# A new order inside the rounds of the retention layers, and an uneven spread of the experts' pieces

### What is the reference?

```python
xn = _layernorm(x)
x = x + _L1_attn_ref(xn, ...) + _L1_ffn_ref(xn, ...)

# _L1_attn_ref: four retention layers, 8 heads of 16
for i in range(4):
    Yr = _retention(_layer_norm(X), Wq[i], Wk[i], Wv[i], Wg[i], Wo[i], gn_s[i], gn_b[i], Dm, cos, sin) + X
    X = gelu(_layer_norm(Yr) @ W1[i]) @ W2[i] + Yr
# _retention: Q, K rotated; att = Q K^T * Dm (causal decay); Y = att V, normalised per head;
#             (silu(x @ Wg) * Y) @ Wo

# _L1_ffn_ref: gate, top 2 of 8 experts, and a shared expert
for e in range(8):
    out = out + comb[:, e:e + 1] * (silu(xf @ wg[e].T) * (xf @ wu[e].T) @ w_down[e].T)
out = out + silu(xf @ sg_gate.T) * (xf @ sg_up.T) @ sg_down.T
```

### Which lines change?

The queues of all four engines in a round are written in a new order; `project` is split in two calls; the masks run in the order 2, 0, 1, 3, and the waits that count them follow (`masked`); the group norm's root is one instruction of 16 values in place of two of 8; the additions and the statistics behind them are separate steps; the last sum and store of each sequence become `finish`. The new `PLAN` has 0 to 3 pieces in a slot and 3 to 9 in a round; of the 98 pieces rounds 15, 16 and 17 get 7, 5 and 4. In the diff, lines taken out of the four `round(h)` are left out: the old order stands in the kernel above.

```diff
--- before.py
+++ after.py
@@ -95,15 +95,28 @@
 SLOTS = 8
+MASK_ORDER = [2, 0, 1, 3]
 PLAN = [
-    0, 1, 1, 1, 1, 1, 1, 0,
-] + 3 * [
-    1, 1, 0, 1, 1, 1, 1, 0,
-] + 13 * [
-    1, 1, 0, 1, 1, 1, 1, 0,
-] + [
-    1, 0, 0, 0, 0, 0, 0, 0,
-    0, 0, 0, 0, 0, 0, 0, 0,
+    1, 1, 2, 0, 1, 0, 3, 1,
+    2, 0, 0, 1, 1, 2, 0, 0,
+    0, 1, 1, 0, 0, 0, 2, 0,
+    2, 0, 0, 1, 1, 0, 1, 1,
+    1, 0, 1, 0, 0, 0, 2, 0,
+    0, 1, 1, 0, 0, 1, 1, 0,
+    1, 1, 1, 0, 1, 1, 0, 1,
+    1, 1, 0, 1, 1, 0, 1, 1,
+    0, 1, 0, 1, 0, 3, 0, 0,
+    1, 0, 1, 0, 0, 0, 0, 1,
+    1, 1, 0, 1, 0, 0, 1, 1,
+    0, 1, 1, 0, 0, 0, 2, 0,
+    1, 0, 1, 0, 1, 1, 0, 1,
+    1, 1, 0, 1, 0, 1, 1, 0,
+    1, 1, 1, 0, 0, 1, 1, 0,
+    2, 0, 0, 1, 0, 1, 0, 1,
+    1, 1, 1, 0, 1, 0, 1, 2,
+    0, 1, 1, 1, 0, 0, 1, 1,
+    0, 2, 0, 1, 1, 0, 0, 0,
 ]
@@ -448,6 +461,10 @@
             head += [("up0", e, 0), ("down0", e - 1, 0), ("up0", e, 1), ("down0", e - 1, 1)]
         head += [("down0", EARLY - 1, b) for b in range(NB)]
+        def masked(m, *groups):
+            return m * NR + max(MASK_ORDER.index(r) for r in groups) + 1
         DOWNS1 = NB * (E1 + 1)
@@ -890,18 +907,25 @@
                         pe.wait_ge(qh_copied, m)
                     transposes(QK_BANK, 0, xh, tiles(m % NA)).then_inc(into_ps, 1)
-                def project(m):
+                def project(m, dst, j):
                     l, s = m // NA, m % 2
+                    for k in range(2):
+                        last = mm(dst[:, k * T:(k + 1) * T], hT[:, (2 * s + k) * P:(2 * s + k + 1) * P],
+                                  wqkvg[:, l, j * T:(j + 1) * T], start=True, stop=True)
+                    return last
+                def project_qk(m):
+                    pe.wait_ge(into_copied, m + 1)
+                    project(m, QK_BANK, 0).then_inc(qk_ps, 1)
+                def project_vg(m):
                     pe.wait_ge(into_copied, m + 1)
                     if m:
-                        pe.wait_ge(att_ready, m * NR - 1)
-                    for j, (dst, done) in enumerate(((QK_BANK, qk_ps), (VG_BANK, vg_ps))):
-                        for k in range(2):
-                            last = mm(dst[:, k * T:(k + 1) * T], hT[:, (2 * s + k) * P:(2 * s + k + 1) * P],
-                                      wqkvg[:, l, j * T:(j + 1) * T], start=True, stop=True)
-                        last.then_inc(done, 1)
+                        pe.wait_ge(att_ready, masked(m - 1, 2))
+                    project(m, VG_BANK, 1).then_inc(vg_ps, 1)
                 def turn_qk(m):
                     s = m % 2
@@ -947,7 +971,7 @@
                 def retain(m, q):
                     s = m % 2
-                    pe.wait_ge(att_ready, m * NR + 2 * q + 2)
+                    pe.wait_ge(att_ready, masked(m, 2 * q, 2 * q + 1))
                     heads = range(4 * q, 4 * q + 4)
                     for k in range(2):
                         c = q * T + k * P
@@ -975,7 +999,7 @@
                     pe.wait_ge(z_ready, m + 1)
                     if m + 1 < LB:
-                        pe.wait_ge(att_ready, (m + 2) * NR)
+                        pe.wait_ge(att_ready, masked(m + 1, 3))
                     for src in (Gbi, Z):
                         for j, k in enumerate(tiles(s)):
                             last = mm(Z_BANK[:, j * P:(j + 1) * P], src[:, k], W["ident"][:, :], start=(src is Gbi and j == 0),
@@ -1014,44 +1038,45 @@
                              [W["w21"][:, (2 * l + j) * P:(2 * l + j + 1) * P] for j in range(2)], range(2)).then_inc(w2_ps, 1)
                 def round(h):
                     if h == -1:
                         sum_rows(passes - 1, 1)
+                    if 0 <= h < LB:
                         scores(h)
+                    if 0 <= h + 1 < LB:
                         turn_into(h + 1)
                     fill(h, 0)
                     if h == -1:
                         spread(passes - 1, 1)
+                    fill(h, 1)
+                    if 0 <= h + 1 < LB:
+                        project_qk(h + 1)
+                        project_vg(h + 1)
+                    if 0 <= h < LB:
                         retain(h, 0)
+                    if 0 <= h - 2 < LB:
+                        turn_mid(h - 2)
+                    if 0 <= h < LB:
+                        retain(h, 1)
+                    fill(h, 2)
                     if h == -1:
                         attention_out(passes - 1, 1)
                     fill(h, 3)
+                    if 0 <= h - 2 < LB:
+                        hidden(h - 2)
+                    if 0 <= h < LB:
+                        turn_y(h)
+                    if 0 <= h - 1 < LB:
+                        turn_z(h - 1)
+                    if 0 <= h - 2 < LB:
                         last_product(h - 2)
+                    if 0 <= h + 1 < LB:
+                        turn_qk(h + 1)
                     fill(h, 4)
+                    if 0 <= h + 1 < LB:
                         state(h + 1)
+                    if 0 <= h - 1 < LB:
+                        out_project(h - 1)
                     fill(h, 5)
                     fill(h, 6)
                     fill(h, 7)
@@ -1260,29 +1285,29 @@
                     A(Hh, FFN_BANK[:, :].rearrange("p (j t) -> p j t", j=2), ACT.Gelu_apprx_tanh).then_inc(gelu_ready, 1)
                 def round(h):
+                    if 0 <= h + 1 < LB:
                         copy_into(h + 1)
                     fill(h, 0)
+                    fill(h, 1)
+                    if 0 <= h + 1 < LB:
+                        gates(h + 1)
+                    if 0 <= h - 2 < LB:
+                        copy_mid(h - 2)
+                    if 0 <= h < LB:
+                        retained(h)
+                    if 0 <= h - 2 < LB:
                         gelu(h - 2)
+                    if 0 <= h < LB:
+                        square(h)
+                    if 0 <= h + 1 < LB:
                         values(h + 1)
+                    if 0 <= h - 1 < LB:
+                        copy_z(h - 1)
                     fill(h, 2)
                     fill(h, 3)
+                    if 0 <= h + 1 < LB:
+                        copy_qk(h + 1)
                     fill(h, 4)
                     fill(h, 5)
                     fill(h, 6)
                     fill(h, 7)
@@ -1408,34 +1433,34 @@
                         last = G.tensor_tensor(dst[:, k], Gs[:, k], row, ALU.mult)
                     last.then_inc(g_scaled, 1)
-                def group_roots(m, k):
+                def roots_into(m):
+                    roots("into", m + NA)
+                def group_roots(m):
                     s = m % 2
-                    heads = slice(H1 * k, H1 * (k + 1))
                     pool.wait_ge(var_read, m + 1)
-                    G.tensor_tensor(rr[:, s, heads], rv[:, s, heads], W["minus_half"][:, 0:H1], ALU.pow).then_inc(var_root, 1)
+                    G.tensor_tensor(rr[:, s], rv[:, s], W["minus_half"][:, 0:2 * H1], ALU.pow).then_inc(var_root, 1)
                 def round(h):
                     fill(h, 0)
                     fill(h, 1)
+                    if 0 <= h + 1 < LB:
                         scale_gates(h + 1)
                     fill(h, 2)
+                    if 0 <= h - 2 < LB - NA:
+                        roots_into(h - 2)
+                    fill(h, 3)
                     if h == -1:
                         between(passes - 1)
                     fill(h, 4)
                     fill(h, 5)
                     fill(h, 6)
+                    if 0 <= h - 1 < LB:
+                        roots("mid", h - 1)
                     fill(h, 7)
+                    if 0 <= h < LB:
+                        group_roots(h)
                 for h in range(-1, LB + 2):
                     round(h)
@@ -1765,7 +1790,7 @@
                 def group_norm(m):
                     s = m % 2
-                    dve.wait_ge(var_root, 2 * m + 2)
+                    dve.wait_ge(var_root, m + 1)
                     dve.wait_ge(weighed, m + 1)
                     V.tensor_tensor(by_head(Z, s), by_head(Z, s), rr[:, s].unsqueeze(2).to_broadcast([P, 16, DH1]), ALU.mult).then_inc(z_ready, 1)
@@ -1774,6 +1799,9 @@
                     dve.wait_ge(wo_ps, m + 1)
                     V.tensor_tensor(by_half(Yr, m % 2), by_half(X if l else xn, b), Z_BANK[:, 0:T], ALU.add).then_inc(wo_added, 1)
+                def stats_mid(m):
                     dve.wait_ge(wo_added, m + 1)
                     stats("mid", m, Yr, 2 * (m % 2))
@@ -1785,54 +1813,70 @@
                     dve.wait_ge(w2_ps, m + 1)
                     V.tensor_tensor(by_half(X, b), by_half(Yr, m % 2), FFN_BANK[:, 0:T], ALU.add).then_inc(ffn_added, 1)
+                def stats_into(m):
                     dve.wait_ge(ffn_added, m + 1)
-                    if l + 1 < L1:
-                        stats("into", m + NA, X, 2 * b)
-                    else:
-
-                        dve.wait_ge(down1_added, DOWNS1 * (b // NB + 1))
```

(127 more changed lines are left out.)

### Where does the old version spend its time?

One profiled execution on the slowest core, in us unless ns is written; L12 is line 12 of the kernel. 1 busy time (PEld: TensorE's weight loads), 2 busy tenths in 40 slices (PEclk: granted clock), 3 DMA queues, 4 the chain that ended last, 5 costly groups with the idle time before them and its releaser, 6 DMA issues.

```text
span 491.8 us, 8505 instructions; the slowest of 8 cores (487.3 to 491.8 us)
## 1 busy us (share of the span) xinstructions
PE 416.6 (85%) x3200; PEld 326.2 (66%) x3200; DVE 294.8 (60%) x874; ACT 220.7 (45%) x419; POOL 162.5 (33%) x197
## 2 busy tenths in 40 slices
PE   2599988977999889789898889888988898889863
PEld 2495655656756556567786678776876786778642
DVE  3335973255259812676676676777777767766622
ACT  3337535441263355243464546444654455546310
POOL 4206753011063220234323533354435234533330
PEclk9799999977999999889998999998998989999956
DMA  7990000000000000000000000000000000000000
GB/s 215 329 328 17 1 1 2 1 2 0 0 1 1 1 1 2 0 1 1 1 1 1 1 1 2 1 1 2 0 1 1 1 3 1 2 2 12 12 11 11
DMA packets 3768, 11.99 MB, mean 24 GB/s; under 512 B 272, under 2 KB 2576, under 8 KB 3472
## 3 DMA queue, kind: packets, MB, share of 16 engines
q1 hardware_dynamic: 3728, 11.45, 7.4%
HBM read 10.92 MB, written 0.52 MB: 23 GB/s over the span
## 4 chain that ended last, share of the span: by engine, by line
PE 65%; DVE 16%; ACT 7%; issue 4%; POOL 4%; DMA 2%; SPq 1%; POOLq 0%; DVEq 0%
PE bank L591 16%; PE bank L902 6%; PE bank L955 4%; PE bank L582 4%; PE bank L584 4%; PE bank L583 3%; PE bank L1006 3%; PE bank L981 3%; PE bank L741 3%; PE bank L958 3%; ACT Pr L1183 3%; DMA s_ffn<-w_ffn 2%; PE bank L578 2%; POOL ln_r_mid L1338 2%; PE bank L762 2%
## 5 line engine op out<-in xcount | busy, mean ns | idle before, releaser
L591 PE MATMUL bank<-s_ffn,hf 128*128 128x128 f32 x544 | 75.8, 285 | 9.7 <-DVE acc L1526 7.4
L591 PEld LDWEIGHTS bank<-s_ffn,hf 128*128 128x128 f32 x544 | 70.3, 199 | 15.9 <-issue 11.4
L1408 POOL TENSOR_TENSOR Km<-Km,s_attn 128x256 f32<-128x256 f32 x32 | 23.1, 742 | 108.8 <-PE bank L981 100.0
L1416 POOL TENSOR_TENSOR rr<-rv,s_start 128x8 f32<-128x8 f32 x32 | 51.7, 1634 | 1.6 <-DVE rv L1756 1.6
L1197 ACT ACTIVATE Km<-bank,s_attn 128x256 f32<-128x256 f32 x32 | 16.7, 562 | 66.3 <-PE bank L578 66.3
L1183 ACT ACTIVATE Pr<-bank 128x384 f32<-128x384 f32 x64 | 28.6, 497 | 37.7 <-PE bank L822 37.7
L1745 DVE TENSOR_TENSOR Pr<-bank,s_attn 128x512 f32<-128x512 f32 x64 | 39.7, 683 | 0.4 <-PE bank L942 0.4
L1084 ACT ACTIVATE hf<-bank 128x512 f32<-128x512 f32 x32 | 18.7, 596 | 46.6 <-PE bank L584 46.5
L1357 POOL TENSOR_TENSOR Kr<-Kg,s_attn 128x512 fp32r<-128x512 f32 x24 | 24.0, 1039 | 40.2 <-DVE Kg L1643 40.2
L1677 DVE TENSOR_REDUCE mx<-bank 128x2 f32<-128x512 f32 (+1 forms) x48 | 31.2, 684 | 2.9 <-PE bank L810 2.7
L1526 DVE SCALAR_TENSOR_TENSOR acc<-bank,comb,acc 128x128 f32<-128x128 f32 x64 | 19.4, 345 | 22.3 <-PE bank L591 22.3
(11 more groups left out here) (164 smaller groups left out, 954.5 us busy)
## 6 DMA issues: line engine op xcount, KB each, us to landing
s_attn<-w_attn SPq DMA_DIRECT2D x1, 3402.0 KB, 20.6
s_ffn<-w_ffn SPq DMA_DIRECT2D x1, 2944.0 KB, 30.7
s_ffn<-w_ffn SPq DMA_DIRECT2D x2, 768.0 KB, 10.0
s_attn<-w_attn SPq DMA_DIRECT2D x1, 583.5 KB, 9.4
s_late<-w_late SPq DMA_DIRECT2D x1, 528.0 KB, 21.6
x_in_xn<-x SPq DMA_DIRECT2D x2, 256.0 KB, 9.7
s_ffn<-w_ffn SPq DMA_DIRECT2D x2, 256.0 KB, 4.7
out<-Kg SPq DMA_DIRECT2D x4, 128.0 KB, 1.8
```

The source lines that it names most:

```text
L591: last = mm(dst[:, col + i * P:col + (i + 1) * P], lhs[j][:, k * P:(k + 1) * P], rhs_blocks[j], start=(j == 0), stop=(j == n - 1))
L1408: last = G.tensor_tensor(dst[:, k], Gs[:, k], row, ALU.mult)
L1416: G.tensor_tensor(rr[:, s, heads], rv[:, s, heads], W["minus_half"][:, 0:H1], ALU.pow).then_inc(var_root, 1)
```

### What were the times without the change?

| | before |
|---|---|
| time, median of 3 runs | 491.44 us |
| time of the profiled execution | 493.58 us |
| its span (slowest core) | 491.8 us (cores 487.3 to 491.8) |
| PE, DVE busy | 416.6 us (85%), 294.8 us (60%) |
| ACT, POOL busy | 220.7 us (45%), 162.5 us (33%) |
| chain that ended last: PE, DVE, ACT | 65%, 16%, 7% |
| granted clock of TensorE, mean by core | 0.939 to 0.956 |

### What was predicted before the run?

The prediction took TensorE to set the time in the rounds from about 206 us, with a chain of short steps at the end. It summed 10 + 5 + 3 = 18 us gained, to 473 us, range 462 to 486.

### Faster or slower?

Run time went down by 8.1%.

The changed kernel takes 452.32 us (median of 4 runs, 451.97 to 452.53) against 491.47 us: a ratio of 0.9186, 95% interval 0.9152 to 0.9219, so 39 us or 8.1% less. The forecast was 473 us with a range of 462 to 486.

What follows compares the result with a forecast made beforehand.

Steps and rivals of the forecast that it cites:

- The wait that goes: Middle rounds: TensorE's feed-forward transposes wait for VectorE's normalisation, 13 times, 16.4 us in all; most expected to go.
- About 6 us of new waits: Full rounds: masks, rotation and the rearranged ScalarE queue were expected to make about 6 us come back as waits.
- 10 us gained: Full rounds: most of the 16.4 us of waiting goes, about 6 us returns as new waits, about 10 us gained.
- 5 us absorbed: End, from 470 us: moved experts' pieces go into 9.6 us of TensorE idle time; 5 us counted as absorbed.
- 3 us of clock: End: the chain runs partly at the upper clock, where steps of 2.09, 2.07 and 1.72 us would halve; 3 us.
- the nine pieces of the last two rounds: End: nine experts' pieces at up to 0.89 us each, at most 8 us, moved from full rounds into idle time.
- The way to end slower: Some 16 rounds each wait 1.5 us anew (24 us), end pieces lengthen the last chain: 498 us; slower by over 1%: 0.06.
- the plan's 8 us: End: the new plan's forecast gain, 5 us of pieces absorbed in idle time and 3 us from the higher clock.

### Why was the prediction wrong: the direction held, the sum was half of what came?

The main cause of the 39 us is that TensorE, which sets the time, is hardly idle any more after the change: 10.1 us from 206 us to the end instead of 38.0, and it works there at a mean granted clock of 0.99 instead of 0.94. Two things do this together. The new order takes a wait of up to 1.3 us out of nearly every round; alone it gave 12.6 us (492.3 to 479.6). The new plan says how many pieces of the experts' work go into each gap between steps; in the new order it gave another 27.3 us (479.6 to 452.3), and in the old order nothing:

| | old plan | new plan |
|---|---|---|
| old order | 491.5 us | 491.75 us (no difference) |
| new order | 479.6 us | 452.3 us |

**The wait that goes.** The prediction took the 16.4 us that TensorE waited for the feed-forward normalisation (13 waits from 200 to 450 us) as the loss in the middle, and said most would go. It went: no such wait is left in that stretch. With the transposes, their copy and the normalisation put back to their old places in the changed kernel, the wait returned with 23.6 us and the kernel took 486.4 us, 34 more. Why they have to move together the prediction only half saw. With the transposes alone moved in the old kernel nothing was gained (492.8 us): VectorE, idle until GpSimd's root was there, did the normalisation and then the masks, and TensorE waited 19.1 us for the masks instead. With the normalisation also moved behind three masks the old kernel took 480.2 us, nearly the 479.6 us of the whole new order with the old plan.

**About 6 us of new waits, 10 us gained.** The prediction set 6 us of new waits against the 16.4 us. The gain came out near: the order alone, with the old plan, gave 12.6 us. The kind of wait did not. Masks, rotation and ScalarE's queue were expected to make TensorE wait anew; with the old plan it waited 10.4 us for the input of the experts' second products (`hf`), and for the masks only 0.2 us.

**The end: 5 us absorbed and 3 us of clock.** The old plan leaves the last two rounds without pieces, and the prediction counted 5 us of moved pieces as absorbed there and 3 us as won by a higher clock. The plan was priced by its end alone, and here the sum failed. With the new plan's last three rounds and an even five pieces in nearly every full round, where the old plan has six, the changed kernel took 459.6 us against the 479.6 us with the old plan: 20.0 us, not 8. In the profiled executions (477.2 and 459.0 us) these are three parts. TensorE's idle time from the hidden product of round 15 to the end fell by 6.1 us (12.2 to 6.1), near the 5 us that were to be absorbed. Its busy time from 206 us on fell by 5.4 us for the same matmuls (244.0 to 238.6), where 3 us of clock had been counted. And its idle time in the rounds ahead of that product fell by 6.8 us (15.0 to 8.3), which was in no term.

Seen by stretch, nothing of this is a shorter end: it took 26.5 us with 70 matmuls and 26.9 us with 144, at a granted clock of 0.73 and 1.00. The higher clock came with the added pieces and helped to take them in; the rounds that they had left were 18.6 us shorter. The prediction counted the nine pieces of the last two rounds; 14 leave the rounds before the last three (82 instead of 96), as round 15 takes five more. By the Trainium skill (TensorE: Matmul & The Clock Gate, Part 1) "the default state is throttled, and activity releases the throttle". By that rule, more work in the gaps of the end also speeds the work that was there; the trace agrees, with 2.09 us for the four matmuls of the last but one hidden product before and 0.86 after.

**The failed step: the full rounds of the new plan stood in no term.** The prediction treated the middle as done once the wait had gone. Taking a piece out of each full round saved the 6.8 us of idle time above; laying the pieces unevenly, 0 to 3 in a gap, saved another 7.3 us (459.6 to 452.3). Together that is 14 of the 21 us by which the forecast fell short. TensorE's idle time from 206 us to the hidden product of round 15 was 15.0 us with six pieces in each round, 8.3 with five, and 3.8 with the uneven plan; its waits for `hf` were 10.4, 4.7 and 2.5 us. Which of the gaps between steps do it is not shown. The rest is made up of terms that were too small: the order (12.6, not 10), the idle time absorbed (6.1, not 5) and the clock (5.4, not 3).

**The way to end slower** was that masks, rotation and copies bind the rounds, and that the pieces at the end lengthen the last chain. The second came true in the old order. There the new plan made the stretch from the hidden product of round 15 to the end 9.0 us longer (31.4 to 40.4), and the rounds ahead only 9.5 us shorter with 82 matmuls fewer, and TensorE idle in them for 28.3 us instead of 24.9. In the new order the same stretch grew by 0.4 us with the even plan. The traces point to the place of the pieces: in the old order they stand behind the last item's transposes, for which TensorE waits, and so come into its chain; in the new order pieces stand ahead of these transposes and fill the wait. No run moved the pieces of the end alone. Adding the terms as if each could be had alone was part of the fault: the plan's 8 us were worth 0 in the old order and 27 us in the new.

Left open is which of the new order's further moves the plan needs: the old order with late transposes and the normalisation behind three masks was not run with the new plan. Open too is what makes late masks harmless. That TensorE waited 4.0 us for them in the new order and 19.1 in the old, with the normalisation ahead of the masks in both, points to the projections and the two gaps for pieces ahead of the retention product; they were not moved by themselves, nor was the order of the masks.

### What carries over to other kernels?

When a wait is taken out of one engine's queue, look at what stands behind its source in the source's own in-order queue: the wait moves to the next consumer unless that queue changes too. When work is moved from the full rounds of a pipeline to its idle end, price both stretches: the idle time that is left in the rounds it leaves, and whether at the end it stands ahead of the waits that it should fill or behind them. To see which stretch a change shortened, cut both traces at the same step of the work; a window of fixed length counted back from the end cannot tell.

### What did the runs show of the hardware that was not expected?

- TensorE's clock falls for short stretches also in the middle. Before the change it was 0.68 in the 5 us from 375 us, when TensorE was busy 3.67 us, but 1.00 from 275 us with only 2.94 us busy; idle time in one such stretch alone does not tell it. After the change, with TensorE busy 149.1 of the 150 us from 250 to 400 us, it was 1.00 throughout.
- GpSimd's power over 16 values a partition took 2898 ns where two over 8 took 1634 ns each: joining them saved 0.37 us, not half.
- ScalarE loads a table 32 times in the layers instead of 28, at 1283 ns each, and the kernel is faster all the same; ScalarE is busy for 50% of the span.
